# A recommendation tower: first layer packed into four row blocks, Gram in four column groups, and a fifth field by one-hot matmuls

### What does this kernel compute?

```python
e = jnp.stack([tbl_0[ids[:, 0]], ..., tbl_31[ids[:, 31]]], axis=1)      # [2048, 32, 256]
iu, ju = jnp.triu_indices(32, k=1)
z = jnp.einsum('bnd,bmd->bnm', e, e)[:, iu, ju]                          # [2048, 496]
h = jnp.concatenate([z, dense_ctx], axis=1)                              # [2048, 512]
h = jnp.maximum(h @ W_top1 + b_top1, 0.0)                                # 512
h = jnp.maximum(h @ W_top2 + b_top2, 0.0)                                # 256
y = h @ W_top3                                                           # 1
```

### Which lines change?

The matrix of dots has a triangle of useful pairs only. Pairs (lo, hi) with hi under 16 are now first copied to a buffer `low` and from there moved by 15 small transfers on SyncE's queue into the rows that the upper half leaves free, so that the first layer has 4 x 4 matmuls instead of 8 x 4; the dense features go to the remaining rows, and the bias moves from a row of ones into the activation. The Gram matmuls take one sample each (32 columns), in four column groups, and the steps' groups are spread over three pairs. Five instead of four fields come by one-hot matmuls; 27 are gathered, the ring has 20 slots, and the places of picks, splits and layers in the loop move.

```diff
-NJ = 8
+HALF = NF // 2
+NJ = HALF // 4
...
-K = 4
+K = 5
...
-RING = 24
+RING = 20
...
-COLS = 2
+COLS = 4
 SPC = 4 // COLS
+SPREAD = [3, 3, 2]
-FIRST_PICK_AT = [3, 6, 9, 12]
-SPLIT_AT = [0, 3, 6, 9]
-PICK_AT = [1, 3, 9, 11]
-LAYER1_AT = [4, 5, 6, 7]
-LAYER2_AT = 10
+FIRST_PICK_AT = [2, 4, 6, 9, 11]
+SPLIT_AT = [0, 2, 4, 6, 9]
+PICK_AT = [3, 5, 7, 9, 11]
+LAYER1_AT = [7, 8, 9, 10]
+LAYER2_AT = 11
 LAYER3_AT = 12
...
-    def steps_due(q):
+    def groups_due(q):
...
                 at = last_pair(t, s) + 2
+                shares = SPREAD
                 if t == 0:
                     at = max(at, FIRST_PICK_AT[-1] + 1 + s // 2)
-                if min(at, NQ) == q:
-                    due.append((t, s))
+                    shares = [GROUPS]
+                for k, share in enumerate(shares):
+                    g0 = sum(shares[:k])
+                    if min(at + k, NQ) == q:
+                        due.append((t, s, range(g0, g0 + share)))
...
         def dots_of_quadrant(copy, t, s, q):
+            src = gram_of(s % 2)[Q * q:Q * q + Q, :, Q * (q % SPC):Q * (q % SPC) + Q].rearrange("p g j -> p j g")
+            here = slice(SS * s + q, SS * (s + 1), 4)
             for jj in range(P // Q):
-                lo = 1 if jj == 0 else 0
-                c0 = Q * (q % SPC) + NJ * jj
-                src = gram_of(s % 2)[Q * q:Q * q + Q, :, c0 + lo:c0 + NJ]
-                dst = dots[Q * jj:Q * jj + Q, t % 2, lo:NJ, SS * s + q:SS * (s + 1):4]
-                last = copy(dst, src.rearrange("p g j -> p j g"))
-            return last
+                j0 = HALF + NJ * jj
+                copy(dots[Q * jj:Q * jj + Q, t % 2, :, here], src[:, j0:j0 + NJ, :])
+            own = Q * (t % 2)
+            return copy(low[own:own + HALF, :, here], src[0:HALF, 0:HALF, :])
...
+                sp.wait_ge(dots_low, (t + 1) * STEPS)
+                sp.wait_ge(dots_high, (t + 1) * STEPS)
+                own = Q * (t % 2)
+                for c in range(HALF - 1):
+                    jj, j = divmod(c + 1, NJ)
+                    sp.dma_start(dots[Q * jj + HALF + c + 1:Q * jj + Q, t % 2, j, :],
+                                 low[own + c + 1:own + HALF, c, :]).then_inc(packed[t % 2], 16)
+                sp.dma_start(dots[HALF:Q, t % 2, 0, :], dense_t[:, t * P:(t + 1) * P]).then_inc(packed[t % 2], 16)
...
-                    pe.wait_ge(dense_loaded[t % 2], 16 * (t // 2 + 1))
+                    pe.wait_ge(packed[t % 2], 16 * HALF * (t // 2 + 1))
...
-                nc.scalar.activation(h1[:, :], mlp_ps[:, :], ACT.Relu).then_inc(h1_ready, 1)
+                for b in range(KH):
+                    last = nc.scalar.activation(h1[:, b * P:(b + 1) * P], mlp_ps[:, b * P:(b + 1) * P], ACT.Relu,
+                                                bias=b1_sb[:, b:b + 1])
+                last.then_inc(h1_ready, 1)
```

More of the change, by code:

```diff
@@ L54, in dlrm_tower @@
     w2: bass.AP,
+    b1: bass.AP,
     b2: bass.AP,
@@ L68, in dlrm_tower @@
     NQ = NG // PAIR
-    assert DH == 2 and DENSE < Q and KH == 4 and NB2 == 2 and NG % PAIR == 0 and RING % PAIR == 0
+    assert DH == 2 and DENSE == HALF and HALF == 16 and KH == 4 and NB2 == 2 and NG % PAIR == 0 and RING % PAIR == 0
     assert SS == P // FG
@@ L88, in steps_due, with steps_done @@
                 at = last_pair(t, s) + 2
+                shares = SPREAD
                 if t == 0:
                     at = max(at, FIRST_PICK_AT[-1] + 1 + s // 2)
-                if min(at, NQ) == q:
-                    due.append((t, s))
-        return due
+                    shares = [GROUPS]
[3 more added lines that the diff above has]
+                        due.append((t, s, range(g0, g0 + share)))
+        return due
+    def steps_done(q):
+        return [(t, s) for t, s, groups in groups_due(q) if GROUPS - 1 in groups]
     def picks_due(t, i):
@@ L120, in dlrm_tower @@
         dots = sb("dots", [P, 2, NJ, P])
+        low = sb("low", [P, HALF, P])
         parts = sb("parts", [P, PARTS, K, VT, D], BF16)
@@ L128, in dlrm_tower @@
         w2_sb = sb("w2_sb", [P, KH, H2])
+        b1_sb = sb("b1_sb", [P, KH])
         b2_sb = sb("b2_sb", [P, NB2])
@@ L149, in dlrm_tower @@
         consts_loaded = sem("consts_loaded")
-        dense_loaded = [sem(f"dense_loaded{i}") for i in range(2)]
+        packed = [sem(f"packed{i}") for i in range(2)]
         ident_zeroed = sem("ident_zeroed")
@@ L153, in dlrm_tower @@
         row_of_ready = sem("row_of_ready")
-        ones_ready = sem("ones_ready")
         rows_ready = sem("rows_ready")
@@ L225, in _ @@
             sp.dma_start(w2_sb[:, :, :], w2.rearrange("(k p) n -> p k n", p=P)).then_inc(consts_loaded, 16)
+            sp.dma_start(b1_sb[:, :], b1).then_inc(consts_loaded, 16)
             sp.dma_start(b2_sb[:, :], b2).then_inc(consts_loaded, 16)
             sp.dma_start(w3_sb[:, :], w3).then_inc(consts_loaded, 16)
-            sp.wait_ge(ones_ready, 1)
             for t in range(NT):
[L230 to L236, removed]
+                if t + 2 < NT:
+                    sp.wait_ge(hot_made, 1 + max(pick_number[t, f] for f in range(K)))
+                    sp.dma_start(want[:, t % 2, :, :],
+                                 picked_ids[t + 2:t + 3, :].broadcast_to([P, K * P])).then_inc(want_loaded[t % 2], 16)
                 if t >= 2:
@@ L276, in transpose_pair, with multiply_groups @@
                 last.then_inc(transposed, 1)
[L278 to L287, removed]
+            def multiply_groups(t, s, groups):
+                if groups[0] == 0:
+                    pairs = last_pair(t, s) + 1
+                    pe.wait_ge(copied_even, (pairs + 1) // 2)
+                    pe.wait_ge(copied_odd, pairs // 2)
+                    if s == 0:
+                        pe.wait_ge(pick_copied, 1 + max(pick_number[t, f] for f in range(K)))
+                    if t * STEPS + s >= 2:
+                        pe.wait_ge(dots_low, t * STEPS + s - 1)
+                        pe.wait_ge(dots_high, t * STEPS + s - 1)
+                for g in groups:
                     for h in range(DH):
@@ L294, in multiply_step @@
                                                     start=(h == 0), stop=(h == DH - 1))
-                last.then_inc(multiplied, 1)
+                if groups[-1] == GROUPS - 1:
+                    last.then_inc(multiplied, 1)
             def pick_rows(t, f):
@@ L317, in layer1 @@
                     pe.wait_ge(dots_high, (t + 1) * STEPS)
-                    pe.wait_ge(dense_loaded[t % 2], 16 * (t // 2 + 1))
+                    pe.wait_ge(packed[t % 2], 16 * HALF * (t // 2 + 1))
                     if t == 0:
-                        pe.wait_ge(consts_loaded, 64)
+                        pe.wait_ge(consts_loaded, 80)
                     else:
@@ L346, in _ @@
                     transpose_pair(q)
-                    for step in steps_due(q):
-                        multiply_step(*step)
+                    for t0, s, groups in groups_due(q):
+                        multiply_groups(t0, s, groups)
                     for u, f in picks_due(t, i):
@@ L356, in _ @@
                         layer3(t - 1)
-            for step in steps_due(NQ):
-                multiply_step(*step)
+            for t0, s, groups in groups_due(NQ):
+                multiply_groups(t0, s, groups)
             for b in range(KH):
@@ L404, in copy_y @@
                 nc.vector.tensor_copy(y[:, t % 2, :], mlp_ps[0:1, 2 * P:3 * P]).then_inc(y_copied, 1)
-            nc.vector.memset(dots[0:Q, :, 0, :], 1.0).then_inc(ones_ready, 1)
             dve.wait_ge(base_loaded, 16)
@@ L418, in _ @@
                 for i, q in enumerate(pairs_of(t)):
-                    for step in steps_due(q - 1):
+                    for step in steps_done(q - 1):
                         copy_dots(*step)
@@ L430, in _ @@
                         copy_y(t - 1)
-            for step in steps_due(NQ - 1) + steps_due(NQ):
+            for step in steps_done(NQ - 1) + steps_done(NQ):
                 copy_dots(*step)
@@ L463, in relu1 @@
                 act.wait_ge(layer1_done, (t + 1) * KH)
-                nc.scalar.activation(h1[:, :], mlp_ps[:, :], ACT.Relu).then_inc(h1_ready, 1)
+                if t == 0:
+                    act.wait_ge(consts_loaded, 80)
+                for b in range(KH):
+                    last = nc.scalar.activation(h1[:, b * P:(b + 1) * P], mlp_ps[:, b * P:(b + 1) * P], ACT.Relu,
+                                                bias=b1_sb[:, b:b + 1])
+                last.then_inc(h1_ready, 1)
             def relu2(t):
@@ L534 @@
     hi = np.maximum(place[iu], place[ju])
-    w1_l[hi // NJ, lo, hi % NJ] = w1[:iu.size]
-    dense = w1.shape[0] - iu.size
-    w1_l[0, :dense, 0] = w1[iu.size:]
-    w1_l[0, dense, 0] = np.asarray(inputs["b_top1"])
+    column = np.where(hi < HALF, lo + 1, hi - HALF)
+    row = np.where(hi < HALF, hi + HALF, lo)
+    w1_l[column // NJ, row, column % NJ] = w1[:iu.size]
+    w1_l[0, HALF:, 0] = w1[iu.size:]
```

(1 more changed line is left out.)

### What did one profiled run look like?

One profiled execution on the slowest core, in us unless ns is written; L12 is line 12 of the kernel. 1 busy time (PEld: TensorE's weight loads), 2 busy tenths in 40 slices (PEclk: granted clock), 3 DMA queues, 4 the chain that ended last, 5 costly groups with the idle time before them and its releaser, 6 DMA issues.

```text
span 622.6 us, 21716 instructions
## 1 busy us (share of the span) xinstructions
PE 569.4 (91%) x9408; PEld 548.7 (88%) x9408; DVE 314.8 (51%) x835; ACT 279.0 (45%) x865; POOL 447.7 (72%) x455
## 2 busy tenths in 40 slices
PE   1566999999999999999999999999999999999886
PEld 1556998999989899898989989899998989899886
DVE  3765645446554544555454455545445554543641
ACT  2533545444434544444454454445445444444552
POOL 6877777777777777777777777777777777777500
PEclk9988999999999999999999999999999999999999
DMA  6684333334343333434333343433334343333300
GB/s 181 215 303 133 112 103 100 106 101 116 100 115 103 107 113 100 115 101 116 106 110 108 99 117 99 118 104 112 105 103 114 102 114 102 106 110 97 92 2 1
DMA packets 26989, 69.43 MB, mean 112 GB/s; under 512 B 8448, under 2 KB 11408, under 8 KB 26768
## 3 DMA queue, kind: packets, MB, share of 16 engines
q0 software_dynamic: 21504, 58.75, 32.9%
q1 hardware_dynamic: 5248, 9.29, 4.8%
q10 hardware_dynamic: 144, 0.01, 0.0%
HBM read 68.01 MB, written 0.01 MB: 109 GB/s over the span
## 4 chain that ended last, share of the span: by engine, by line
PE 89%; DVE 5%; issue 3%; DMA 1%; ACT 1%; POOL 0%; DVEq 0%; ACTq 0%
PE pick_ps L309 27%; PE gram_ps L293 21%; PE mlp_ps L324 19%; PE tr_ps L274 16%; PE mlp_ps L332 5%; PE mlp_ps L339 2%; DVE rest L396 2%; DVE hot L384 1%; DVE parts L398 1%; DMA emb<-tables,rows 1%; DVE dots L210 1%; DVE xt L194 1%; ACT parts L460 1%; ACT xt L454 0%; DMA ids<-idx 0%
## 5 line engine op out<-in xcount | busy, mean ns | idle before, releaser
L260 POOL DMA_INDIRECT emb<-tables,rows x448 | 446.9, 997 | 139.2 <-issue 134.9
L309 PE MATMUL pick_ps<-hot,parts 128*128 128x128 bf16 x3072 | 186.0, 222 | 16.0 <-ACT xt L454 11.2
L309 PEld LDWEIGHTS pick_ps<-hot,parts 128*128 128x128 bf16 x3072 | 178.1, 99 | 20.6 <-issue 14.1
L194 DVE COPY xt<-tr_ps 128x256 f32<-128x256 f32 x224 | 84.5, 419 | 201.4 <-PE tr_ps L274 200.8
L210 ACT COPY dots<-gram_ps 32x64 f32<-32x64 f32 (+1 forms) x512 | 134.8, 263 | 87.5 <-PE gram_ps L293 53.9
L210 DVE COPY dots<-gram_ps 32x64 f32<-32x64 f32 (+1 forms) x512 | 133.4, 261 | 74.1 <-PE gram_ps L293 50.6
L293 PEld LDWEIGHTS gram_ps<-xt 128*64 128x64 f32 x4096 | 125.0, 138 | 27.8 <-issue 27.8
L293 PE MATMUL gram_ps<-xt 128*64 128x64 f32 x4096 | 133.3, 223 | 16.5 <-issue 16.5
L274 PE MATMUL tr_ps<-ident,emb 128*128 128x128 f32 x896 | 129.1, 277 | 14.3 <-DMA emb<-tables,rows 14.3
L324 PE MATMUL mlp_ps<-dots,w_sb 128*128 128x128 f32 x1024 | 126.0, 277 | 3.1 <-DVE dots L210 3.1
L324 PEld LDWEIGHTS mlp_ps<-dots,w_sb 128*128 128x128 f32 x1024 | 119.1, 192 | 4.5 <-DVE dots L210 3.4
(11 more groups left out here) (16 smaller groups left out, 45.4 us busy)
## 6 DMA issues: line engine op xcount, KB each, us to landing
emb<-tables,rows POOLq DMA_INDIRECT x448, 2.8
stage<-picked SPq DMA_DIRECT2D x8, 512.0 KB, 3.8
want<-picked_ids SPq DMA_DIRECT2D x16, 128.0 KB, 3.2
w_sb<-w SPq DMA_DIRECT2D x1, 2048.0 KB, 10.3
w_sb<-w SPq DMA_DIRECT2D x1, 512.0 KB, 11.1
dots<-dense_t SPq DMA_DIRECT2D x16, 8.0 KB
out<-y SPq DMA_DIRECT2D x16, 0.5 KB
ids<-idx SPq DMA_DIRECT2D x1, 210.0 KB, 4.0
```

The costliest lines, as they stand in the source:

```text
L194: last = copy(xt[:, :, b0:b0 + ns, f0:f0 + nf], src)
L260: nc.gpsimd.indirect_dma_start(out=emb[:, g % RING, :], out_offset=None, in_=tables, in_offset=bass.IndirectOffsetOnAxis(ap=rows[:, g:g + ...
L309: last = nc.tensor.matmul(pick_ps[:, h, :], parts[:, i, f, v, h * P:(h + 1) * P], hot[:, n % 2, v, :], start=(v == 0 and i == 0), stop=(v ...
```

### How fast was the old version?

| | |
|---|---|
| time, median of 3 | 626.86 us (625.34 to 627.12) |
| the profiled execution, its own time | 625.03 us |
| its span in the trace | 622.6 us |
| PE busy | 569.4 us (91%) |
| POOL busy | 447.7 us (72%) |
| DVE, ACT busy | 314.8 us (51%), 279.0 us (45%) |
| mean granted clock of TensorE | 0.995 |
| chain that ended last | PE 89%: picks (L309) 27%, Gram (L293) 21%, first layer (L324) 19%, transposes (L274) 16% |

### Did it help?

Change in run time: +25.1%.

The changed kernel takes 781.6 us (780.5 to 790.0) against 626.2 us (625.3 to 627.1) of the kernel before: a ratio of 1.251, 95% interval 1.242 to 1.260. The trace of the changed kernel is of an execution of 781.5 us.

What follows compares the result with a forecast made beforehand. TensorE and GpSimd's gathers bound the kernel side by side; afterwards gathers lead: Gram begins near 77 us, 388 remaining gathers take 494 to 505, ending near 577, then about 27: span near 602, 606 us measured, range 591 to 630.

Steps and rivals of the forecast that it cites:

- the price of the packing: After the last gather: 16 packing transfers at 0.31 us of issue plus their landing, about 7 us.
- first layers waiting for the packing: Milder slower case, together with no Gram gain: kernel ends near 635 us; slower in all had chance 0.11.
- 27 us behind it: Kernel's end: what follows the last gather shrinks from 33 to about 27 us.
- The Gram in four column groups: Gram on TensorE: four groups of 32 columns take 42 ns, 1.36 instead of 2.02 us a step, 2.6 us a tile.
- the forecast's strongest rival: Gram passes keep 31.6 ns, a step doubles to 4.04 us, kernel ends near 740 us; slower in all: 0.11.
- The first layer's half: First layer on TensorE: the change removes 32 of 64 passes a tile, so 3.6 us.
- the fifth field: One more one-hot field on TensorE: adds 2.7 us a tile; in the prologue Gram begins near 77 instead of 65.4 us.
- The gathers as the next limit: GpSimd sets the tile: 27 gathers at 1.30 us are 35.1 us, hiding most of the Gram's gain.

### Why was the prediction wrong?

The forecast was 606 us, faster; the kernel took 781.6 us, 25% slower.

**The main cause** of the slower time is the packing of the first layer's rows, a serial chain that ends too late in every tile. SyncE issues 15 small transfers one after another at 0.78 us each (11.8 us), the dense one lands 2.5 us after the start of its own issue, and the first layer can start 14.3 us after the last copies. TensorE is there after 5.9 us. It waited 146.3 us in 16 tiles, and in the tile looked at it then ran the next 7 us at a granted clock of 0.56. With the 15 transfers left out the kernel took 633.0 us, so 148.6 of the 155.4 us are theirs. With the same transfers issued into a buffer that nobody waits for it took 636.9 us, so it is the wait, not the traffic.

**The step that failed** was the price of the packing: 16 transfers at 0.31 us of issue plus their landing, about 7 us, charged once, to the end of the kernel. It was wrong twice. The larger fault is the count. The same chain stands before the first layer of each of the 16 tiles, because TensorE runs in program order and asks for the rows at a fixed place in its loop; the overlap that hides such a chain was 5.9 us, and the chain took 14.3. So a tile took 44.8 us where the forecast let the gathers set it at 35.1. With the four pieces of the first layer two pairs later in the loop the wait fell to 66.7 us and the time to 756.5 us. The forecast did name "first layers waiting for the packing", but inside a milder case priced near 635 us, for which no duration was worked out.

The other fault is the price. The 0.31 us was that of a transfer of another kind, 16 rows of dense features from DRAM with nothing ahead of it; the 15 that move rows inside SBUF took 0.78 us each from start to start. Standing in a run is not what makes them dear: by its median over the 16 tiles the first, with none of them ahead of it, is the longest (0.89 us, 15 rows), and the last the shortest (0.54 us, one row). Place and rows change together, so which of them counts is not shown. The dense transfer took 0.58 us behind the 15 instead of 0.31. Even at 0.31 us the chain would have lasted an estimated 15 x 0.31 + 2.5 = 7.2 us and cost some 1.2 us in every tile.

The sum itself holds a slip that changes nothing: the last gather's end at 577 us and 27 us behind it make a span of 604, not 602, and the time lies 2.4 us above the span, which gives the 606 us forecast.

**The clock** was not in the sum at all. Before the change TensorE was hardly ever idle and was granted 0.995; with the waits it was 0.891, and with the packing transfers left out 0.970. The same 13728 instructions were busy 583.7 us with the waits and 556.1 without.

**The Gram in four column groups** was priced by its overlap at 42 ns for four passes, 1.36 us a step. Three lines of TensorE's timeline in the changed kernel:

```profile
390.23 0.46 PE L310 MATMUL gram_ps<-xt 128*32 128x32 f32 x32
390.62 2.85 PE L327 MATMUL pick_ps<-hot,parts 128*128 128x128 bf16 x48
393.31 2.00 PE L350 MATMUL mlp_ps<-h,w_sb 128*128 128x128 f32 x16
```

32 passes start at 390.23 us and the instruction behind them at 390.62, 12.2 ns each or 49 ns for four, the change to the next instruction included: 1.56 instead of 2.02 us a step. The mechanism was right and the size a little off; the forecast's strongest rival, 31.6 ns for every pass and so a step twice as long, did not come. The Trainium skill's page "TensorEngine Tiling (Array Packing)", in Performance Considerations, puts about 60 cycles of overhead on each matmul, an estimated 25 ns at 2.4 GHz, and warns against tiling over a dimension that is already small. Paid by one pass after another that would be 100 ns for four; the trace has 49, and the measurement decides.

**The first layer's half, and the fifth field**: 512 instead of 1024 instructions of the first layer were run, and a field's picks cost 2.7 us from their start to the next instruction's, as forecast. Gram began at 78.3 us instead of 65.4; 77 was forecast.

**The gathers as the next limit** were named, but priced too low. With the packing transfers left out they took 452.9 us, the fixed pauses of 0.30 us between them 126.2 us, and waits for ring slots 29.4 us, of which 22.4 us fell into the first 100 us. From there on GpSimd waited 6.9 us for TensorE in 512 us, and a kernel with some 21 us less work for TensorE took 632.9 against 633.0 us: the gathers set the pace. The forecast let the last one end near 577 us at 1.27 to 1.30 us a gather; it ended near 612. When the Gram began, at 77.7 us there, 44 were out, as forecast, but the other 388 took 534 us, 1.38 us each. So even without the packing the change would have been no gain: 633.0 against 626.2 to 627.0 us. A gather was busy 1.05 us on average instead of 1.00 before the change. The trace shows where: 66 gathers took over 1.1 us (37 before), and 62 of them overlapped VectorE's making of a one-hot matrix, against 72 of the 366 shorter ones; the fifth field raises these matrices from 64 to 80. That the one stretches the other was not tested.

**Issuing from a second queue** shortens the chain but not for free: with seven of the transfers on ScalarE's queue the wait before the first layer fell to 20.0 us, ScalarE's copies came 5.2 us later in each tile, and the kernel took 725.4 us. The Trainium skill's page "DMA: Bandwidth & Descriptors", section "Issuing engines are not separate DMA queues", says that several issuing engines save only the time of initiating a transfer, usually small beside the transfer; here that time was 11.8 of the 14.3 us, the larger part.

### What carries over to other kernels?

A chain of small transfers between two engines' work is priced as count times the issue time, plus one landing, and is set against the work that the consumer has between the producer's end and its own request, in each pass of the loop and not only at the end. The issue time is taken from transfers of the same kind: here one of another kind was too low by a factor of 2.5. And an engine that shares the lead with another gives back only what the other leaves: with the packing out of the way, 12 passes less a tile on TensorE were worth nothing while the gathers took as long.

### What did the runs show of the hardware?

- On SyncE's queue a transfer of 1 to 15 rows of 512 bytes inside SBUF took 0.54 to 1.48 us of issue (median 0.72), while a lone one of 16 such rows from DRAM took 0.31 us. That same dense transfer took 0.58 us behind the run of 15. Two queues issuing at once each kept 0.75 to 0.80 us a transfer. What in the issue takes that long was not separated.
- While ScalarE's queue issued seven transfers, 5.2 us in the tile shown, ScalarE copied nothing.
- In a wait of 8.65 us the clock granted to TensorE was 0.77, in the 7 us behind it 0.56, then 1.00 again; with the wait in every tile the mean went to 0.891.
- Float32 passes of 32 columns in four column groups followed each other every 12.2 ns, where 64 columns in two groups had taken 31.6 ns.
